# One statistics pass for both SwiGLU norms, in-place token selection, and the selection matrix after the second GELU mixture

### What is the reference?

```python
def _layernorm(x, axis=-1, eps=1e-05):
    m = jnp.mean(x, axis=axis, keepdims=True)
    v = jnp.var(x, axis=axis, keepdims=True)
    return (x - m) / jnp.sqrt(v + eps)

def _L1_ffn_ref(x, w1, b1, w2, b2, w3, b3, gate_w, gate_b):      # GELU mixture: 8 experts, top 2
    gate_weights = jax.nn.softmax(x @ gate_w + gate_b, axis=-1)
    topk_vals, topk_idx = jax.lax.top_k(gate_weights, TOP_K)
    h = jax.nn.gelu(jnp.einsum('bse,neh->bsnh', x, w1) + b1, approximate=False)
    h = jax.nn.gelu(jnp.einsum('bsnh,nhk->bsnk', h, w2) + b2, approximate=False)
    expert_out = jnp.einsum('bsnh,nhe->bsne', h, w3) + b3
    ...

def _L3_ffn_ref(x, ln_scale, ln_bias, gate_w, Wg, Wu, Wd, sWg, sWu, sWd):   # SwiGLU mixture
    xf = x.reshape(-1, H)
    mu = jnp.mean(xf, axis=-1, keepdims=True)
    var = jnp.var(xf, axis=-1, keepdims=True)
    xn = (xf - mu) * jax.lax.rsqrt(var + LN_EPS) * ln_scale + ln_bias       # the second norm, for the gate alone
    logits = xn @ gate_w.T
    probs = jax.nn.softmax(logits, axis=-1)
    tk_probs, tk_idx = jax.lax.top_k(probs, TOP_K)
    tk_probs = tk_probs / (jnp.sum(tk_probs, axis=-1, keepdims=True) + EPS)
    ...
    out = _swiglu(xf, sWg, sWu, sWd)
    for e in range(NUM_EXPERTS):
        out = out + w[:, e:e + 1] * _swiglu(xf, Wg[e], Wu[e], Wd[e])

x = L0_attn_x
...
x = x + 0.5 * _L1_ffn_ref(_layernorm(x, axis=-1), ...)
x = x + _L1_attn_ref(_layernorm(x, axis=-1), ...)
x = x + 0.5 * _L1_ffn_ref(_layernorm(x, axis=-1), ...)
x = x + 0.5 * _L2_ffn_ref(_layernorm(x, axis=-1), ...)          # 64 routed experts
x = x + _L2_attn_ref(_layernorm(x, axis=-1), ...)
x = x + 0.5 * _L2_ffn_ref(_layernorm(x, axis=-1), ...)
x = x + 0.5 * _L3_ffn_ref(_layernorm(x, axis=-1), ...)
x = x + _L3_attn_ref(_layernorm(x, axis=-1), ...)
x = x + 0.5 * _L3_ffn_ref(_layernorm(x, axis=-1), ...)
```

### What was edited?

Four things are done.

- The two norms of a SwiGLU mixture share one pass of statistics. Both variances are made from it, the power is taken of both at once (8 columns for four tiles, 4 for two, where two calls took 4 and 4, or 2 and 2), and the second scaling comes after the first one's result has been split.
- TensorE transposes the second norm's result in the middle of `up(0)`, and VectorE makes the hidden values of the shared expert (`hidden(0)`) after `softmax_in` instead of ahead of the logits' copy.
- The selection of a core's own tokens writes its last step straight into x, with no copy back.
- The GpSimd stream of layer 1 builds the selection matrix after the second GELU mixture's work, where it came before it.

```diff
+class NormPair:
+    def __init__(self, m, src, dst, dst2, tiles):
+        self.m, self.src, self.dst, self.dst2, self.tiles = m, src, dst, dst2, tiles
+        self.n, self.first = m.n_ln, m.n_norm
+        halves = tiles // HALF
+        self.other = namedtuple("Other", "first tiles dst")(self.first + halves, tiles, dst2)
+        m.n_ln += 1
+        m.n_norm += 2 * halves
+
+    def dve_first(self, eng, ch):
+        m, nt = self.m, self.tiles
+        for t in range(nt):
+            last = eng.bn_stats(m.stats[:, t, :], self.src[:, t, :])
+        ch.link(last)
+        for t in range(nt):
+            last = eng.bn_aggr(m.mv[:, t, :], m.stats[:, t, :])
+        ch.link(last)
+        eng.tensor_scalar(m.var[:, nt:2 * nt], m.mv[:, 0:nt, 1], 1 + LN_EPS, LN_EPS * LN_EPS, ALU.mult, ALU.add)
+        eng.tensor_scalar(m.var[:, 0:nt], m.mv[:, 0:nt, 1], 1.0, LN_EPS, ALU.mult, ALU.add).then_inc(m.ln_var, 1)
+
+        eng.wait_ge(m.ln_rstd, self.n + 1)
+        self.scale(eng, self.dst, 0)
+        eng.wait_ge(m.ln_norm, self.first + nt // HALF)
+
+    def dve_other(self, eng):
+        self.scale(eng, self.dst2, self.tiles)
+        eng.wait_ge(self.m.ln_norm, self.first + 2 * (self.tiles // HALF))
+
+    def scale(self, eng, dst, at):
+        m = self.m
+        for t in range(self.tiles):
+            last = eng.tensor_scalar(dst[:, t, :], self.src[:, t, :], m.mv[:, t, 0:1], m.rstd[:, at + t:at + t + 1],
+                                     ALU.subtract, ALU.mult)
+            if t % HALF == HALF - 1:
+                last.then_inc(m.ln_norm, 1)
+
+    def pool(self, eng):
+        m, n = self.m, 2 * self.tiles
+        eng.wait_ge(m.ln_var, self.n + 1)
+        eng.tensor_tensor(m.rstd[:, 0:n], m.var[:, 0:n], m.mhalf[:, 0:n], ALU.pow).then_inc(m.ln_rstd, 1)
...
 class SwigluMoe:
...
-        self.norm = Norm(m, m.x, m.xn, tiles)
+        self.norm = NormPair(m, m.x, m.xn, m.xn2, tiles)
         self.turn = Turn(m, self.norm, [(m.xt[:, :], None, None), (xh, None, None)])
-        self.norm2 = Norm(m, m.x, m.xn2, tiles, twice=True)
-        self.turn2 = Turn(m, self.norm2, [(self.xa, "l3_s", "l3_b")])
+        self.turn2 = Turn(m, self.norm.other, [(self.xa, "l3_s", "l3_b")])
...
     def pool(self, eng):
         self.norm.pool(eng)
-        self.norm2.pool(eng)
...
-        self.norm.dve(eng, ch)
+        self.norm.dve_first(eng, ch)
         self.split_weights(eng, 0)
         self.turn.wait(eng)
         eng.tensor_tensor(self.xl, m.xt[:, 0:self.n], self.xh.bitcast(F32), ALU.subtract).then_inc(s.x_split, 1)
-        self.norm2.dve(eng, ch)
+        self.norm.dve_other(eng)
         self.split_weights(eng, 1)
...
-        hidden(0)
-
         eng.wait_ge(s.const, 32)
         eng.wait_ge(s.logits, 1)
...
         softmax_in(eng, ch, m, z3, nt, s.exp_in)
+        hidden(0)
         eng.wait_ge(s.exp, 1)
...
             for half, bank in ((0, 0), (1, 2)):
+                if e == 0 and half == 1:
+                    self.turn2.pe(eng)
                 for j in range(2):
...
         up(0)
-        self.turn2.pe(eng)
         eng.wait_ge(s.const, 32)
         self.turn2.wait(eng)
...
 class OwnFirst:
...
-        eng.scalar_tensor_tensor(out=front, in0=b, scalar=second, in1=front, op0=ALU.mult, op1=ALU.add)
-        ch.link(eng.scalar_tensor_tensor(out=back, in0=b, scalar=first, in1=back, op0=ALU.mult, op1=ALU.add))
-        ch.link(eng.tensor_copy(m.x[:, :, :], m.xn[:, :, :]))
+        ch.link(eng.scalar_tensor_tensor(out=a, in0=b, scalar=second, in1=front, op0=ALU.mult, op1=ALU.add))
+        ch.link(eng.scalar_tensor_tensor(out=b, in0=b, scalar=first, in1=back, op0=ALU.mult, op1=ALU.add))
...
 LAYERS = [
...
-    lambda m: [GeluMoe(m, 0), RotaryAttention(m), Selector(m), GeluMoe(m, 1)],
+    lambda m: [GeluMoe(m, 0), RotaryAttention(m), GeluMoe(m, 1), Selector(m)],
```

More of the change, by code:

```diff
@@ L110, in __init__ @@
         self.mv = sb("mv", [P, TB, 2])
-        self.var = sb("var", [P, TB])
-        self.rstd = sb("rstd", [P, TB])
-        self.mhalf = sb("mhalf", [P, TB])
+        self.var = sb("var", [P, 2 * TB])
+        self.rstd = sb("rstd", [P, 2 * TB])
+        self.mhalf = sb("mhalf", [P, 2 * TB])
         self.small = sb("small", [P, 64])
```

### Where does the old version spend its time?

One profiled execution on the slowest core, in us unless ns is written; L12 is line 12 of the kernel. 1 busy time (PEld: TensorE's weight loads), 2 busy tenths in 40 slices (PEclk: granted clock), 3 DMA queues, 4 the chain that ended last, 5 costly groups with the idle time before them and its releaser, 6 DMA issues. The chain is left out here.

```text
span 889.3 us, 13987 instructions; the slowest of 8 cores (877.9 to 889.3 us)
## 1 busy us (share of the span) xinstructions
PE 776.5 (87%) x4693; PEld 548.8 (62%) x4693; DVE 557.1 (63%) x1421; ACT 442.2 (50%) x1031; POOL 241.8 (27%) x289
## 2 busy tenths in 40 slices
PE   4879989885999999987988999787789978987978
PEld 2436656564885356666875775466557747853767
DVE  4456666663546776644447786563768857755954
ACT  2457777423761066636748662422467503216942
POOL 1000000002323644462328860131496400000000
PEclk9765886697999999998999999979799998997999
DMA  4466999604234000010123210300303021110001
GB/s 144 165 213 235 282 317 309 184 1 145 86 105 157 0 1 2 1 53 26 43 55 132 70 56 0 110 1 2 116 18 90 18 72 35 57 29 1 2 2 36
DMA packets 32105, 75.00 MB, mean 84 GB/s; under 512 B 5009, under 2 KB 16289, under 8 KB 29730
## 3 DMA queue, kind: packets, MB, share of 16 engines
q1 hardware_dynamic: 32034, 74.10, 26.5%
HBM read 52.98 MB, written 21.10 MB: 83 GB/s over the span
## 5 line engine op out<-in xcount | busy, mean ns | idle before, releaser
L77 PE MATMUL bank<-parts 128*128 128x512 f32 (+1 forms) x346 | 144.1, 416 | 22.7 <-ACT arena L621 8.8
L1294 ACT ACTIVATE arena<-arena,small 128x512 f32<-128x512 f32 (+3 forms) x160 | 104.6, 655 | 65.6 <-DVE small L1281 65.3
L81 PE MATMUL bank<-parts 128*128 128x512 f32 (+1 forms) x346 | 136.7, 395 | 0.1
L78 PE MATMUL bank<-parts 128*128 128x512 f32 (+1 forms) x346 | 136.2, 394 | 0.0
L219 POOL TENSOR_TENSOR rstd<-var,mhalf 128x4 f32<-128x4 f32 (+1 forms) x15 | 14.5, 969 | 390.5 <-DVE var L205 390.5
L1281 DVE CUSTOM_DVE_ANT_0 arena<-bank,arena 128x512 f32<-128x512 f32 (+3 forms) x128 | 74.5, 584 | 55.3 <-PE bank L1268 43.2
L1326 PE MATMUL bank<-mats,arena 128*128 128x128 f32 x544 | 98.7, 317 | 2.2 <-issue 0.9
L77 PEld LDWEIGHTS bank<-parts 128*128 128x128 f32 x346 | 68.2, 197 | 49.0 <-issue 17.1
L1326 PEld LDWEIGHTS bank<-mats,arena 128*128 128x128 f32 x544 | 66.6, 157 | 39.7 <-issue 28.9
L81 PEld LDWEIGHTS bank<-parts 128*128 128x128 f32 x346 | 68.2, 197 | 15.7 <-DVE parts L488 1.0
L1340 DVE COPY arena<-bank 128x512 f32<-128x512 f32 (+2 forms) x112 | 70.3, 629 | 10.2 <-PE bank L1326 10.1
(11 more groups left out here) (326 smaller groups left out, 1446.0 us busy)
## 6 DMA issues: line engine op xcount, KB each, us to landing
shift<-arena SPq DMA_DIRECT2D x16, 1280.0 KB, 8.6
arena<-shift SPq DMA_DIRECT2D x16, 1024.0 KB, 11.0
arena<-in_l_w SPq DMA_DIRECT2D x68, 192.0 KB, 3.5
arena<-in_l_w SPq DMA_DIRECT2D x16, 514.0 KB, 4.9
arena<-in_l_w SPq DMA_DIRECT2D x9, 384.0 KB, 3.4
arena<-in_l_qk SPq DMA_DIRECT2D x8, 258.0 KB, 2.7
stacks<-in_stacks SPq DMA_DIRECT2D x1, 1280.0 KB
arena<-in_l_w SPq DMA_DIRECT2D x9, 128.0 KB, 2.1
```

Of the source, the lines that this page charges most:

```text
L77: pe.matmul(out, wh, xh, start=start, stop=False)
L78: pe.matmul(out, wl, xh, start=False, stop=False)
L81: return pe.matmul(out, wh, xl, start=False, stop=stop)
L1294: eng.activation(sc, sc, ACT.Exp, scale=-1.0, bias=self.at(self.stats, i), accum_out=self.sum_of(i)).then_inc(s.exp, 1)
```

### How long did it take before?

| what | value |
|---|---|
| time, median of 3 runs | 891.51 us (890.75 to 898.3) |
| profiled execution, its own time | 891.22 us |
| its span on the slowest core, core 7 | 889.3 us (877.9 to 889.3 over the cores) |
| busy: PE, DVE, ACT, POOL | 776.5, 557.1, 442.2, 241.8 us |
| mean granted TensorE clock, core 7 | 0.909 |
| layer 1, second GELU mixture: `var` on DVE | 395.40 to 395.80 us |
| its first split of weights on ACT (L465), third of three, ends | 391.34 us |
| its last split on POOL (L472), start and length | 449.96 us, 1.27 us |
| its last update of x on DVE (L515), start and length | 458.23 us, 1.13 us |
| layer 3, copy of own tokens (L2515), start and length | 728.35 us, 0.43 us |
| first SwiGLU mixture: second statistics (L200, L203, L205) | 734.54 to 736.03 us |
| its second power on POOL | 736.11 us, 1.01 us |
| its transposes of the second norm, logits products (L792) | start at 738.48 and 740.07 us |
| its `up(1)` on PE, first product | starts at 740.95 us |
| last SwiGLU mixture: transposes of the first norm | start at 854.95 us |
| its second statistics, logits products (L792) | start at 856.47 and 860.09 us |

### What was predicted before the run?

The places were taken as serial stretches, where a saving counts once and only if the next stage was waiting for it. Terms 0.8 + 0 + 0.9 = 1.7 us took 891.5 to 889.8 us, range 887 to 893 us.

### Faster or slower?

The kernel needs nearly the same time, 0.48% less.

| | before | after |
|---|---|---|
| median of 19 executions | 891.68 us | 887.93 us |
| ratio, 95% interval | | 0.9952 (0.9931 to 0.9974) |
| profiled execution, its own time | 891.22 us | 887.23 us |
| spans of the eight cores, mean | 883.7 us | 879.5 us |
| core 7: span, mean granted clock | 889.3 us, 0.909 | 879.0 us, 0.899 |

The kernel got faster by 0.5%, which is 4.3 us by the ratio, with an interval of 2.3 to 6.2 us. The medians hold every execution, the ratio only those in which neither die of the chip ran slower at a lower clock.

A forecast was written before the change was run, and what follows sets the result against it.

The forecast's parts named there:

- GELU entry: Layer 1's second GELU mixture: GpSimd's power can come 1.2 us earlier, TensorE's filler products limit the gain to 0.8 us.
- last SwiGLU mixture: Logits 1.3 us earlier, hidden values cost about 0.4 net, wider power hides behind fillers; down product 0.9 us earlier.
- first SwiGLU mixture: Logits about 1 us earlier, but the experts' weights on VectorE end the wait before the first down product; counted 0.
- matrix at the end of the layer: Selection matrix in its new place would run from 451.2 to 458.3 us, hidden before x's last update ends at 459.4.
- way to a slower kernel: Stretched matrix ends after x's last update, holding layer 1's barrier, while up(1) runs wholly at half clock: about 894 us.
- term for the down product: Last SwiGLU mixture: the down product, which waited 1.91 us for the weights, moves by 0.9 us.

### Why the prediction came near the time, and where it was short

The forecast was 889.8 us from 891.5, a gain of 1.7 us, and "within 1%". The measured gain is 4.3 us by the ratio 0.9952, with an interval of 2.3 to 6.2 us, and a time of 887.9 us. The direction was right, the size was short by more than half, and two of the three terms were too small: the GELU entry by 1.0 us and the last SwiGLU mixture by 1.6. That the forecast came as near as it did is in part luck: the attention between the SwiGLU mixtures, which had no term, took about 1.5 us back.

**The main cause.** Two places got shorter. The last SwiGLU mixture got 2.5 us shorter: its logits come 1.5 us earlier, and TensorE's stretch at half clock (granted clock 0.50) no longer falls into the loop over its experts, which is worth 1.4 us. The second GELU mixture got 1.8 us shorter: GpSimd's power no longer waits behind the 7.04 us of the selection matrix, and less of the half clock falls into the matmuls behind the entry. This is from eight profiled executions of eight cores each, of the two kernels and of six variants of them. The last mixture with its store took 39.6 us in three kernels with the old order of work and 37.1 us in three with the new one. The second GELU mixture took 65.9 us in the three kernels where the selection matrix stands ahead of it, and 64.1 us in the five where it doesn't. The first SwiGLU mixture gave nothing (59.1 us with the old order, 59.3 with the new), and the attention behind it took about 1.5 us more, by its clock (67.5 us in the four kernels with the old first mixture, 69.0 in the two with the whole change of the SwiGLU side). The sum is 2.5 + 1.8 - 0.2 - 1.5 = 2.6 us, or 0.3%; it lies inside the interval of the ratio, near its small end. The 1.7 us between 2.6 and the 4.3 of the ratio are not located in any stage. If all of the attention's 1.5 us belongs to the SwiGLU side, that side brought 2.5 - 0.2 - 1.5 = 0.8 us net, and the matrix's new place 1.8. The ratios to the kernel before can't confirm such small parts: with the matrix alone moved behind the mixture it was 0.9955 (0.9921 to 0.9989), with it moved ahead of the attention instead 1.0013 (0.9983 to 1.0043), with the SwiGLU side alone 1.0012 (0.9974 to 1.0049), and with the last SwiGLU mixture alone changed 0.9983 (0.9951 to 1.0014). What the stages gained is measured; what that is worth in the kernel's time is added up from them.

**GELU entry: mechanism right, size half.** The step was that GpSimd's power waited behind the 7.04 us matrix, could come 1.2 us earlier, and would be cut to 0.8 us by the fillers, TensorE's 20 products on an idle tile. Measured: the power came 0.25 us after the variance, the transposes followed on the last filler, and the stretch shrank from 5.32 to 4.38 us, on every core and in every kernel with the matrix out of the way. The 0.8 us were 0.95. What the sum lacked is another 0.8 us behind the entry: the mean of the rest fell from 60.55 to 59.74 us. There the first activations stand behind a table load of 1.28 us with TensorE idle for 4.4 us, and half clock sets in around that gap. Where exactly differs from core to core: with the matrix out of the way 30 of 40 cores took 59.2 to 59.7 us for the rest and ten 60.4 to 60.7, with it ahead 22 of 24 took 60.2 to 60.8. The busy time by windows of the kernel before, core 7, in that idle time and in the matmuls behind it (the columns are the window, its length, the busy time of PE, PE's weight loads, DVE, ACT and POOL with their counts, then the granted clock, the DMA share and GB/s):

```profile
403.30:407.60 4.30, 0.00 (x0) 0.03 (x1) 1.25 (x4) 3.51 (x6) 0.00 (x0) 0.89 0.00 0
407.60:420.59 12.99, 12.98 (x53) 10.82 (x54) 7.44 (x16) 9.77 (x17) 4.62 (x4) 0.78 0.00 0
```

The same windows of the kernel after, core 7:

```profile
393.70:397.90 4.20, 0.00 (x0) 0.00 (x0) 1.15 (x4) 3.41 (x6) 0.00 (x0) 0.62 0.00 0
397.90:409.88 11.98, 11.87 (x53) 10.04 (x54) 7.56 (x17) 9.75 (x17) 4.64 (x4) 0.85 0.00 0
```

After the change more of the half clock falls into time in which TensorE idles anyway (0.62 against 0.89), and the same 53 matmuls behind it take 11.98 us instead of 12.99.

**The matrix at the end of the layer: right.** It was to end ahead of the last update of x, and did, by 1.1 us; VectorE's update beside it took 1.13 us, as without it. Of the way to a slower kernel that was named, a stretched matrix holding the barrier did not come about; up(1) of the first SwiGLU mixture wholly at half clock did, on three of eight cores. The Trainium skill, "GPSIMD Engine Reference", section 1, says that GpSimd shares its SBUF interfaces with VectorE, with contention where a VectorE instruction has two SBUF inputs or runs in a 2-port mode; the update, which takes one of its two tensors from PSUM, shows none. A row that was longer beside GpSimd is the variance at the mixture's entry: 0.37 to 0.40 us while GpSimd split weights, with the matrix ahead of it, and 0.17 us with GpSimd idle, in all eight executions. Whether that is this contention, no run here tells.

**First SwiGLU mixture: 0 predicted, 0.2 us slower measured.** The step was that the shorter way to the logits is eaten up by the shared expert's hidden values, put into the chain to the experts' weights. The eight-column power took 1.64 us (1.6 were estimated). The copy gave back 0.33 us (0.46 were reckoned), and the first transposes came 0.37 us later (0.3). The logits then came 1.1 us sooner behind them by the mean, 0.7 us sooner in all. The hidden values, put behind the start of the softmax, took that back, but differently than foreseen: on five of eight cores not the weights' chain but up(1) ends last there, held back 2.08 us (1.2 were reckoned) and run at half clock, wholly on three of them and mostly on two. On the three others up(1) had full clock, the weights ended last, and the first down product came 1.6 us earlier than on the five. With the hidden values put back ahead of the logits' copy it came 1.1 us earlier by the mean.

**Last SwiGLU mixture: 0.9 us predicted, 2.5 measured.** The step that failed is the term for the down product, twice. First, its own size: it came 1.2 us earlier, not 0.9, because the logits came 1.5 us earlier (1.3 were reckoned) and the later hidden values cost 0.32 us (0.4). Second, and larger, the prediction moved the loop behind the down product as a block. The loop got shorter by itself: from the first down product to the last update of x 21.84 us before and 20.43 after, by the mean. Both lengths are in the old kernel already. The windows of its core 2, up to the first down product and behind it, columns as above:

```profile
845.50:860.24 14.74, 10.39 (x53) 8.40 (x51) 8.02 (x36) 6.60 (x11) 1.39 (x2) 0.84 0.00 0
860.24:882.00 21.76, 21.76 (x154) 20.89 (x155) 10.89 (x32) 5.22 (x14) 0.00 (x0) 0.87 0.10 31
```

The same of the kernel before, core 7:

```profile
850.57:865.29 14.72, 10.45 (x52) 8.47 (x51) 8.00 (x36) 6.61 (x11) 1.39 (x2) 0.88 0.00 0
865.29:885.70 20.41, 19.79 (x156) 18.57 (x156) 11.47 (x34) 5.17 (x14) 0.00 (x0) 1.00 0.12 33
```

And of the kernel after, core 7:

```profile
842.06:855.58 13.52, 10.42 (x52) 8.61 (x51) 6.99 (x32) 6.60 (x11) 1.01 (x1) 0.87 0.00 0
855.58:876.00 20.42, 19.78 (x156) 18.57 (x156) 11.50 (x34) 5.18 (x14) 0.00 (x0) 1.00 0.11 33
```

At full clock (1.00) the loop takes 20.4 us; core 2 of before ran it at 0.87, and its loop took 22.8 us to the last update of x. What decides is where the stretch at half clock lies, by the granted clock of each core:

| order of work in the last mixture | cores | half clock | loop |
|---|---|---|---|
| old, three kernels | 7 | 3.4 us from up(1) on, ends 1.2 to 1.3 us ahead of the loop | 20.4 us |
| old | 9 | from up(1) on, 5.6 to 5.7 us into the loop | 22.8 to 22.9 us |
| old | 8 | 3.4 us, begins 0.8 to 1.4 us into the loop | 21.8 us |
| new, four kernels | 32 | over by the start of the loop, or none | 20.4 us on 30 |
| new, hidden values back ahead of the logits' copy | 8 | on 7 from 0.6 to 1.0 us ahead of the loop on | 22.9 to 23.1 us on 6, 21.7, 20.4 |

The two cores of the fourth row that took longer (21.4 and 21.8 us) were granted 0.81 in the loop. TensorE's idle time for the experts' weights just ahead of the loop was 1.9 to 2.1 us in the first two rows and 3.1 in the third, 0.57 to 0.65 us or 1.8 in the fourth, 2.9 in the last; its length alone doesn't tell, as the first two rows have the same. The last row does: there only the place of the hidden values differs from the changed kernel, up(1) comes early and is over 2.9 us ahead of the loop, and half clock begins in that gap. So the later hidden values, which the prediction booked as a cost, fill that gap with up(1) and keep half clock out of the loop: in this mixture they cost 0.32 us and save 2.1. The Trainium skill, "TensorE: Matmul & The Clock Gate", section "Part 1: The HAM clock gate", says that the clock of the array is set by how busy TensorE has been recently; the traces agree with it in the gap of 2.9 us, in which seven of eight cores fell to half clock.

**Not foreseen: the last attention.** It took 66.6 us by the median before and 69.8 after, with a granted clock of 0.914 and 0.834 on average, though no instruction of it changed. In the four kernels with the old first mixture the mean is 67.5 us, in the four with a changed one 68.8. With the new order in the last mixture alone it was 67.8 us, from 66.5 to 69.4 on the cores. With the hidden values put back ahead of the logits' copy it was 68.1 us on all eight cores. So part of it is chance of the execution and part seems to go with the changed first mixture; how much belongs to each, and by which way, is open.

**The range and the chances.** 887 to 893 us held the measured 887.9 us, close to its lower end.

### What carries over to other kernels?

When an engine's queue holds a long operation that nobody needs yet, look for the next short operation behind it that somebody does need; here it cost 0.95 us at the entry, and any idle place gave that back. When a chain is shortened, don't move the stage behind it as a block: ask where the stretch at half clock will now lie. Work that fills TensorE's time just ahead of a dense loop kept that stretch out of it and brought 1.4 us in the loop, and an earlier start of one projection, which only moved the idle time next to the loop, lost 2.1 us there. And where the cores of one execution differ by more than the change is worth, stages with the same length on all eight cores tell more than a ratio: two kernels with the same 1.5 us off the same stage read 0.9955 and 1.0013.

### What did the runs show of the hardware that was not expected?

- GpSimd's power grows with its columns: 0.70 us for two per partition, 1.01 for four, 1.64 for eight; an estimate from these three is 0.16 us a column on top of some 0.4 us.
- The matrix of 128 x 4096 took 7.03 to 7.04 us on all 64 cores, in all three places in which it was put, beside VectorE's updates of x or beside its copies and statistics.
- VectorE's variance of 128 x 4 took 0.37 to 0.40 us on the 24 cores where GpSimd was splitting weights at that time, and 0.17 us on the 40 where GpSimd was idle.
- With the hidden values back ahead of the logits' copy, TensorE's half clock set in on core 2 after an idle time of 2.3 us (from 854.4 us to 856.7 us). Such stretches of 6.8 us, on six cores, made a 20.4 us loop one of 22.9 to 23.1 us.
- In the attention behind the first SwiGLU mixture, the same instructions ran for 66.5 to 71.1 us on the cores of eight executions, by the clock that each was granted; layer 1's attention, at full clock throughout, took 121.46 to 121.50 us on all 64 cores.
